# Temperature stage: the scores of a batch as four row-tile matmuls of 512 columns

### What is the reference?

```python
Q = _linear(query, Wq, bq).reshape(b, sq, h, dk).transpose(0, 2, 1, 3)
K = _linear(key, Wk, bk).reshape(b, sk, h, dk).transpose(0, 2, 1, 3)
V = _linear(value, Wv, bv).reshape(b, sk, h, dk).transpose(0, 2, 1, 3)
qk = jnp.einsum('bhqd,bhkd->bhqk', Q, K)          # 16 batches, 16 heads, 128 x 128, dk = 8
scores = qk / math.sqrt(dk)
mean_sim = scores.mean(axis=(-2, -1))
max_sim = scores.max(axis=-1).mean(axis=-1)
probs = jax.nn.softmax(scores, axis=-1)
entropy_proxy = jnp.var(probs, axis=-1, ddof=1).mean(axis=-1)
feats = jnp.stack([mean_sim, max_sim, entropy_proxy], axis=-1)
hidden = jax.nn.gelu(_linear(feats, w1, b1), approximate=False)
hidden = jax.nn.gelu(_linear(hidden, w2, b2), approximate=False)
log_t = jnp.clip(_linear(hidden, w3, b3), LOG_T_MIN, LOG_T_MAX)
t = jnp.exp(log_t)[..., None]
attn = jax.nn.softmax(qk / (2.0 * t), axis=-1)
```

### What does the change do?

The scores of a whole batch, both of its units, are made at once by four matmuls of 512 columns, one for each quarter of the rows, each into a bank of its own; one matmul streams the four copies of the keys side by side. The order of TensorE goes by batches: the scores of batch b, then the shifts of the two units of batch b-1. The scores of a batch wait for both exponentials of the batch two before. The signal `scores` still counts units: it comes from the second and the fourth matmul. The other engines are as before.

```diff
-                def step(n, m):
-                    if unit(n):
-                        u = m % 2
-                        if n >= 4:
-                            pe.wait_ge(s["exped"], n - 3)
-                        for j in range(4):
-                            for a in range(2):
-                                last = score(nc, K, K.bank[2 * m + a][:, j * S:(j + 1) * S], 4 * (2 * u + a) + j, n // 2, True)
-                        last.then_inc(s["scores"], 1)
-                    if unit(n - 1):
-
-                        m1 = (m - 1) % 4
-                        pe.wait_ge(s["top"], n)
-                        for a in range(2):
-                            tops = K.top[:, (n - 1) * UH + 4 * a:(n - 1) * UH + 4 * a + 4].unsqueeze(2).to_broadcast([P, 4, S])
-                            last = nc.tensor.matmul(K.bank[2 * m1 + a][:, :], minus[:, :], tops, start=False, stop=True,
-                                                    skip_group_check=True)
-                        last.then_inc(s["shifted"], 1)
-                by_unit(pe, step, 1)
+                def scores(b):
+                    wait_from(pe, s["exped"], 2 * (b - 1), b, 2)
+                    cols = slice(b * S, (b + 1) * S)
+                    for j in range(4):
+                        rows = slice(ROWS * j, ROWS * (j + 1))
+                        last = nc.tensor.matmul(K.bank[4 * (b % 2) + j][:, :], K.qT[rows, cols], K.k4[rows, :, cols],
+                                                start=True, stop=True, skip_group_check=True, tile_position=(ROWS * j, 0))
+                        if j % 2:
+                            last.then_inc(s["scores"], 1)
+
+                def shift(n, m):
+                    pe.wait_ge(s["top"], n + 1)
+                    for a in range(2):
+                        tops = K.top[:, n * UH + 4 * a:n * UH + 4 * a + 4].unsqueeze(2).to_broadcast([P, 4, S])
+                        last = nc.tensor.matmul(K.bank[2 * m + a][:, :], minus[:, :], tops, start=False, stop=True,
+                                                skip_group_check=True)
+                    last.then_inc(s["shifted"], 1)
+
+                def step(b):
+                    if there(b):
+                        scores(b)
+                    if there(b - 1):
+                        for n in (2 * b - 2, 2 * b - 1):
+                            shift(n, n % 4)
+                pipelined(pe, step, 1)
```

### What does the profiler show before the change?

The page is one execution under the profiler, slowest core; times in us unless marked ns, Lnnn a source line. Parts: engine busy times, 40 slices in busy tenths (PEclk is TensorE's granted clock), DMA queues, the critical chain, the costliest instruction groups (busy, mean ns, idle before and its releaser), DMA issues. The chain is left out here.

```text
span 1030.7 us, 13630 instructions
## 1 busy us (share of the span) xinstructions
PE 620.9 (60%) x4496; PEld 409.3 (40%) x4496; DVE 677.9 (66%) x2096; ACT 455.9 (44%) x886; POOL 191.8 (19%) x244
## 2 busy tenths in 40 slices
PE   4775100000006765556944799996999967999634
PEld 2353100000005344445712477775555535777511
DVE  5875999999995422211276687775578872444488
ACT  3351234444331311121143566664567654777534
POOL 7500000000000000000000000000078863666300
PEclk9898555555557855555656899998899985999956
DMA  2006400000002100000000000001000000000001
GB/s 63 0 1 214 121 0 1 1 1 0 0 1 86 39 0 0 1 0 1 0 1 0 1 2 2 3 1 42 0 2 1 1 1 1 3 2 2 2 0 41
DMA packets 19544, 16.36 MB, mean 16 GB/s; under 512 B 4434, under 2 KB 16658, under 8 KB 18962
## 3 DMA queue, kind: packets, MB, share of 16 engines
q1 hardware_dynamic: 19474, 15.49, 5.1%
HBM read 10.24 MB, written 5.24 MB: 15 GB/s over the span
## 5 line engine op out<-in xcount | busy, mean ns | idle before, releaser
L610 ACT ACTIVATE r_decayed<-r_hist,gb 128x64 f32<-128x64 f32 x256 | 75.4, 340 | 117.8 <-DVE r_hist L736 117.2
L792 PE MATMUL ps<-ident,xn 128*128 128x128 f32 x16 | 3.6, 419 | 200.5 <-PEq L568 200.5
L1306 PE MATMUL ps<-k,qT 32*128 32x128 f32 x1536 | 114.5, 291 | 2.3 <-DVE t_minus_ident L1656 1.2
L1306 PEld LDWEIGHTS ps<-k,qT 32*128 32x128 f32 x1536 | 96.2, 194 | 46.9 <-issue 44.9
L911 PE MATMUL ps<-x_gs,WT 128*128 128x16 f32 x254 | 76.4, 381 | 52.2 <-DVE x_gs L996 52.2
L996 DVE TENSOR_TENSOR x_gs<-x_state,x_gate 128x16 f32<-128x16 f32 x127 | 23.5, 185 | 118.4 <-ACT x_state L951 118.4
L911 PEld LDWEIGHTS ps<-x_gs,WT 128*128 128x128 f32 x254 | 63.6, 309 | 73.6 <-DVE x_gs L996 71.8
L1433 ACT ACTIVATE xn<-ps 128x512 f32<-128x512 f32 x128 | 72.5, 593 | 44.6 <-PE ps L1364 44.2
L792 PEld LDWEIGHTS ps<-ident,xn 128*128 128x128 f32 x16 | 3.3, 224 | 200.7 <-issue 200.7
L951 ACT ACTIVATE x_state<-ps 128x16 f32<-128x16 f32 x128 | 23.4, 183 | 127.4 <-PE ps L911 119.8
L1587 PE MATMUL ps<-top_temper,t_minus_ident 128*128 128x512 f32 x128 | 66.9, 648 | 0.8 <-DVE top_temper L1661 0.8
(11 more groups left out here) (375 smaller groups left out, 1484.6 us busy)
## 6 DMA issues: line engine op xcount, KB each, us to landing
qkv_dram<-f_qkv SPq DMA_DIRECT2D x3, 1024.0 KB, 6.4
heads_k<-qkv_dram SPq DMA_DIRECT2D x1, 1024.0 KB, 7.8
heads_v<-qkv_dram SPq DMA_DIRECT2D x1, 1024.0 KB, 8.9
heads_q<-qkv_dram SPq DMA_DIRECT2D x1, 1024.0 KB, 5.1
o_dram<-heads_q SPq DMA_DIRECT2D x1, 1024.0 KB, 4.5
out_dram<-x_res SPq DMA_DIRECT2D x4, 256.0 KB, 2.4
x_raw<-in_L_ffn_w_dram SPq DMA_DIRECT2D x2, 256.0 KB, 2.8
ctrl_W<-in_L_attn_ctrl_W_dram SPq DMA_DIRECT2D x1, 272.0 KB, 3.3
```

Of the source, the lines that this page charges most:

```text
L610: nc.scalar.activation(decayed[:, h, :, :], hist[:, t, h, :, 0:HD], ACT.Copy, scale=gam[:, h, t:t + 1]).then_inc(s["decayed"], 1)
L1306: return nc.tensor.matmul(out, K.qT[rows, cols], K.k4[rows, h % 4, cols], start=start, stop=True, skip_group_check=True, tile_position=(ro ...
```

### How fast was the old version?

| what | value |
| --- | --- |
| median of 3 runs | 1033.69 us (1032.96 to 1033.84) |
| the profiled execution | 1032.43 us, span 1030.7 us |
| TensorE busy (PE) | 620.9 us, 60% |
| VectorE busy (DVE) | 677.9 us, 66% |
| ScalarE busy (ACT) | 455.9 us, 44% |
| GpSimd busy (POOL) | 191.8 us, 19% |
| scores of three attention stages, L1306 | 1536 matmul records, 114.5 us |
| shift, L1587 | 128 matmul records, 66.9 us |

### What was predicted before the run?

TensorE was taken to set the temperature stage's pace; batches of 7.6 us instead of 6.0, fourteen times, add 22 us, with start and last pair about cancelling: 1056 us, range 1039 to 1063 us.

### Faster or slower?

The edit hardly moved the run time (+0.48%).

The changed kernel takes 1037.79 us (median, 1036.37 to 1042.04), the kernel before in the same session 1032.96 us. The ratio is 1.0048, with a 95% interval of 1.0026 to 1.0071: about 5 us slower.

What follows compares the result with a forecast made beforehand.

Steps and rivals of the forecast that it cites:

- TensorE sets the pace of the stage: Temperature stage before the change: TensorE busy in all 98 us between 742 and 840 us, 3.00 us per eight-head unit.
- The scores of a batch take 2.2 us, five slots of 0.44, because only neighbouring quarters overlap: Scores on TensorE: each quarter's second record waits for its first, so about 2.2 us a batch against 2 x 1.09 before.
- The wait for the exponential of the unit shifted last moves onto the path: Scores of batch b need batch b-2's banks: ScalarE done 5.25 us after a pair's first shift, scores start near 5.35.
- Before, a unit's scores waited for the exponential three units back: Temperature stage before the change: the exponential that a unit's scores waited for was long done.
- A batch takes 7.6 us, fourteen times: 22 us: Temperature stage: a batch takes 7.6 us instead of 6.0, fourteen times, so stage and end come 22 us later.
- the way to no loss: Temperature stage: all four quarters stream together, scores take 0.9 us, a batch about 6.2 us, the kernel 1034.5 us.
- the terms for the two ends: Temperature stage: later first shift costs some 4 us at the start; last pair, waiting for no scores, gives about as much back.
- a fall in the new idle time: TensorE's clock in the temperature stage: falling while TensorE newly idles, it would push the time beyond the range.

### Why the direction was right and the size wrong

The cause of the measured 5 us is TensorE's clock behind the changed stage, and not the stage. The profiled stage became 2.7 us shorter (117.84 against 120.52 us), and the attention behind it, whose code is the same, 7.4 us longer (113.35 against 105.98 us), because the clock, at half since the small network, came back 31.0 us after the temperatures were ready instead of 14.6 us. The last part became 1.0 us longer, where the clock came back from another fall 61.0 us into it instead of 58.8 us. The return in the attention hangs on the moment at which the attention starts: with 2.6 us of waiting put ahead of it (unused copies on VectorE), so that it started as late after the start of the stage as before, the changed kernel fell from 1037.8 to 1033.4 us, and with 1.0 us of waiting put ahead of it the kernel before rose from 1032.2 to 1041.1 us. The forecast direction came true by luck: the stage that I expected to lose 22 us gained 2.7 us, and the loss behind it stood in no term of my sum.

- "TensorE sets the pace of the stage": right. Before, it was busy in all of the 98 us looked at, 3.00 us a unit.
- "The scores of a batch take 2.2 us, five slots of 0.44, because only neighbouring quarters overlap": wrong, and the step that failed first. They take 1.07 us. All four quarters run together, each for two records of about 0.43 us. I had taken two records of one matmul as a barrier for the next quarter. That was a guess on order, and the trace of before spoke against it: the scores of its first two units, over all four quarters, took 1.72 us for 32 records, where 2.25 us would have been due with no overlap of the units. Sixteen narrow matmuls that go round four quarters take 1.10 us, so the width is not what matters. Eight records of 512 columns one after another would take 8 x 0.43 = 3.4 us, so by this estimate the quarters gain a factor of 3.2. The Trainium skill, "TensorE: Matmul & The Clock Gate", "Measured speedup vs the span model", gives a measured speedup of 3.07 for four row tiles of 32 rows and 512 columns. The estimate from this trace comes close to that.
- "The wait for the exponential of the unit shifted last moves onto the path": right, and nearly right in size. From the first shift of a pair to the next scores I had 5.35 us, measured were 5.16 us, 1.46 us of them idle. With the scores moved behind one more shift the idle time went, a batch fell from 6.23 to 4.96 us and the kernel to 1015.8 us.
- "Before, a unit's scores waited for the exponential three units back": a slip. It is the one four units back, whose banks they take; it was long done either way, so nothing in the sum hangs on it.
- "A batch takes 7.6 us, fourteen times: 22 us": wrong in size, mainly as a result of the scores. The batch took 6.23 us instead of 6.02, fourteen times: some 3 us. The case that I had named as the way to no loss, all four quarters streaming together, had 6.2 us a batch and 1034.5 us in all; for the batch it was right. Of the terms for the two ends, the 4 us at the start did not appear (first shift 2.73 us into the stage, before 2.77), and the end gave back 0.9 us. At equal clock the new order costs 94.1 - 92.0 = 2.1 us.
- The clock: I named only a fall in the new idle time. That did not come (1.00 from 742 to 835 us with 1.46 us idle in every 6.23). What came I had not priced: 4.5 us gained at the start of the stage, where the kernel before ran at half clock for 10 us and the changed one did not, and 8.4 us lost behind the stage. The forecast "slower" was thus met by a part that the sum did not hold. Had attention and last part met the clock as before, the kernel would by estimate have been some 3 us faster than before, since the stage and all ahead of it are together 3.1 us shorter.

Still open: why the clock of the kernel before falls at the start of the stage and that of the changed one does not, and where exactly the good and the bad moments lie. The attention started 118.17 us after the start of the stage in the changed kernel with 0.33 us of waiting added and 118.31 us after it in the changed kernel with narrow scores, and the clock came back 30.6 and 20.3 us later.

### What carries over to other kernels?

When half of a product's row quarters are idle, spread the matmuls over all four, into four banks; that halved the cost of the scores, in wide and in narrow matmuls alike. But a wider step takes more banks at once, and its wait moves to the unit touched last: put one more piece of other work between that unit and the wait, which here was worth 14.5 us in the stage. And before a difference of half a per cent is put down to a change, compare the granted clock of the parts that the change does not touch: shift the moment by a microsecond or two of plain waiting, and see whether the difference stays.

### What did the runs show of the hardware that was not expected?

- Plain waiting can speed a kernel up and slow it down by far more than its own length: +2.6 us gave -4.4 us, +1.0 us gave +9 us.
- The clock stayed at half for up to 23 us with TensorE recorded as busy without a gap (23.00 of 23 us at 0.50 in the changed kernel with unused matmuls added where TensorE waits), while the same code came to full clock 14 us after the temperatures in other kernels.
- Each us that the clock comes back later in this attention costs 0.45 us: 113.35 - 105.98 us for 31.0 - 14.6 us.
- The half clock costs the small network 2.7 us of some 14 us: with unused matmuls that held the clock up, the stage took 117.87 instead of 120.52 us and, in the changed kernel, 115.17 instead of 117.84 us.
